# Two-layer attention kernel on 8 cores: second query half of the second attention taken over both key halves at once, masks cast by ScalarE, a new order

## The chip, the cores and the metric

One Trainium2 chip, all 8 cores, one batch element on each core, no exchange between them. The metric is the device time of the slowest core in microseconds. A profile is one execution, read on its slowest core. Engines in the rows: PE is TensorE (PEld its weight loads), DVE is VectorE, ACT is ScalarE, POOL is GpSimd, SP is SyncE, which only issues DMAs here.

## The reference, cut to what matters

```python
x = x + _layernorm(_L0_attn_ref(_layernorm(x), Wq, Wk, Wv, Wo))   # 8 heads of 64, rotary, causal, T = 1024
x = x + _layernorm(_L0_ffn_ref(_layernorm(x), ...))               # second attention: 8 heads of 16, no mask
# inside _L0_ffn_ref
attn = jnp.einsum('bhqk,bhkd->bhqd', softmax(einsum('bhqd,bhkd->bhqk', q, k) * scale), v)
# widths of the projections in and out shrink by token quarter: 128, 64, 32, 16 columns
```

Each core has 1024 tokens of 128 features. The second attention is full: each query sees all 1024 keys, and its logits are so large that a maximum has to be subtracted before the exponential.

## The kernel before, in words

The tokens are two halves of 512 (four tiles of 128). The first attention goes in eight steps (four pairs of heads for each half). Each step makes its rotated q and k (`rot`: PE, then a product on VectorE, then a sum on GpSimd), splits them into a rounded part (ScalarE) and a rest (VectorE) (`split`), stacks these by DMA (`stack`), takes row maxima on PE and VectorE (`max1`), carries them by a small transpose (`top1`) and a DMA into the operand, and then computes scores, exponentials and value products (`unit1`, `pv1`).

The second attention has query half a, key half b and head group g (two groups of four heads). For each block (a, b, g):

- `max2` (L1073, L1513): 16 matmuls of 128x512 on PE, each followed by one maximum reduction on VectorE.
- `top2` (L1077, L1193, L888): a small transpose of those maxima, a negating copy on ScalarE, and one DMA that writes them as a row of the stacked q operand (`qs`), so that the score matmul subtracts them.
- `unit2` (L966, L1132): 16 score matmuls of 128x512, each followed by one exponential on ScalarE.
- `pv2` (L982): four times four value matmuls, summed over the four key tiles in one of two banks `O[g]`.
- `oev` (L1179): the bank is copied out by ScalarE.

Since each block had its own maximum, `finish(a)` joins the two key halves: `wts` (L1520 to L1523, L1174) makes the two weights from the maxima, `o2T` (L903, L1530 to L1540) transposes each of the four copied banks on PE, and VectorE multiplies by the weight, adds the two, takes the reciprocal of the sum column and multiplies. `aoT`, `resid`, `fproj`, the last norm, `add` and `store` follow.

The causal mask of the first attention is added by a matmul against constants: `kmask` with the identity `identr` for the scores (L940), `qmask` with the same identity for the maxima (L1026). Both are made once at the start, in `masks` (L1494 to L1504), four instructions of VectorE.

No engine's order is written out by hand. `list_schedule` (L458) takes every item with its path over engines (`PATH`), its durations (`TIME` L203, `time_of` L240), its latencies, the landing times of the loads (`LANDED` L214) and what it needs (`needs` L279), and puts them in order by the length of what is behind them plus a table of pulls by group (`PULL` L577). From that come the order on each engine, the use of the six banks of the ring, and every semaphore count. `BLOCKS2` (L81) fixes the order of score blocks among themselves: before it is a, then b, then g. In `masks`, `TIME` has 1.0 us.

The ring has six banks; a `max2` or `unit2` matmul waits for a free one (`free_bank` L906). Stacked q and k of half 1 lie where the first attention's operands were, so they are made only after its last steps.

Of the kernel before, what the change touches and what calls it, by code (L numbers as in the profile page):

```python
# [19 lines left out]
ALU = mybir.AluOpType  # L20
# [60 lines left out]
BLOCKS2 = [(a, b, g) for a in range(2) for b in range(2) for g in range(GROUPS)]  # L81
# [85 lines left out]

def finish(c):
    return ([("wts", c)] + [("o2T", c, g, b) for g in range(GROUPS) for b in range(2)]
            + [("aoT", c), ("resid", c), ("fproj", c)] + norm_of("f", c) + [("add", c), ("store", c)])  # L170
# [4 lines left out]
OEVS = [("oev",) + k for k in BLOCKS2]  # L175
MAX2 = [i for k in BLOCKS2 for i in maxima2(*k)]
# [29 lines left out]
    "recip": (1.72,), "scale": (0.61,), "oproj": (3.6,), "x1": (0.61,),  # L206
    "xnT": (0.44, 0.68), "proj2": (0.9, 1.1, 0.75, 5.0), "v2p": (0.9, 0.61), "max2": (0.23, 0.6),
    "top2": (0.22, 0.17, 0.5), "oev": (0.49,), "wts": (0.6, 0.2), "o2T": (0.44, 1.1), "aoT": (0.44, 0.49),
    "resid": (1.6, 0.8), "fproj": (0.9, 0.47), "add": (0.65,), "store": (0.5,), "clear": (4.3, 0.5), "masks": (1.0,),
# [5 lines left out]
    (("stats", "x", 0), "V"): 4.9, (("stats", "x", 1), "V"): 7.9, (("y0T", 0), "P"): 6.0, (("wsplit", 0), "A"): 7.4,  # L215
    (("wsplit", 1), "A"): 13.2, (("wsplit", 4), "A"): 13.9, (("masks",), "V"): 14.1, (("rot", 0, "k", 0), "V"): 11.2,
# [7 lines left out]
def path_of(item):  # L224
# [4 lines left out]
    if k == "top1":  # L229
        return "VPAS" if half_of(item[1]) else "PAS"  # L230
    if k == "unit1":
        return "PAG" if item[2] else "PA"
# [7 lines left out]
def time_of(item, engine):  # L240
    k = item[0]
    columns = 2.29e3
    if k == "top1":
        return {"V": 0.1, "P": 0.22, "A": 0.17, "S": 1.3}[engine]
    if k == "stats":
        return 1.4 if engine == "V" else 2.3 if item[1] == "y" else 1.75
    if k == "wsplit" and item[1]:
        return 0.49 if engine == "A" else 1.24
    if k == "norm":
        return 0.8 if engine == "A" else 1.05  # L250
    if k == "normp":
        return 0.75
    if k == "o2T" and engine == "V":
        return 1.8 if item[3] else 0.36
    if k == "unit1":
# [3 lines left out]
        return {"P": own, "A": 0.06 + (c1 - c0) / 1200, "G": 0.95 if len(groups) == 2 else 1.24}[engine]  # L259
# [19 lines left out]
def needs(item):  # L279
# [69 lines left out]
    if k in ("max1", "max2", "top1", "top2"):  # L349
        family = maxima1(item[1]) if k[-1] == "1" else MAX2  # L350
        at = family.index(item)
        if k == "max1":
            out["P"] += [(("stack", item[1], w), "S") for w in "kq"]
            if item[1] == 0:
                out["P"].append((("masks",), "V"))
        if k == "max2":
            _, a, b, h, _ = item
            out["P"] += [(("proj2", a, "q", h // 4), "S"), (("proj2", b, "k", h // 4), "S")]
# [8 lines left out]
    if k in ("unit1", "unit2"):  # L367
        u = UNIT_AT[item]
        out["P"].append((("top1", item[1]) if k == "unit1" else ("top2",) + item[1:4], "S"))
# [17 lines left out]
    if k in ("pv1", "pv2"):  # L387
# [9 lines left out]
        if k == "pv2" and item[4] == 0:  # L397
            m = BLOCKS2.index(item[1:4])
            out["P"].append((OEVS[m - GROUPS], "A") if m >= GROUPS else (("scale", STEPS - 2 + item[3]), "V"))
# [15 lines left out]
    if k == "o2T":  # L415
        _, a, g, b = item
        out["P"].append((("oev", a, b, g), "A"))
        out["P"].append((("wts", a), "A") if not b else (("o2T", a, g, 0), "V"))
        if g and not b:
            out["P"].append((("o2T", a, 0, 1), "V"))  # L420
        if a and not g and not b:
            out["P"].append((("o2T", 0, GROUPS - 1, 1), "V"))
# [112 lines left out]
ACT_DOES = tuple(k for k in ACT_FREES if k != "oproj") + ("y0T", "wsplit", "split", "oev", "wts", "norm", "resid")  # L535
POOL_TILES = ("normp", "resid")
DVE_DOES = tuple(k for k in DVE_FREES if k != "sum1") + ("stats", "split", "recip", "scale", "x1", "proj2", "wts", "add", "masks")
DVE_FREE_RUNNING = ("recip", "max1", "max2", "rot", "split", "proj2", "top1")
LINKS = {"stats": 1, "wts": 1, "masks": 2}


def increments(item):
# [15 lines left out]
    if k in DVE_DOES or (k == "top1" and half_of(item[1])) or item in (("norm", "proj", 0), ("norm", "proj", 1), WSPLITS[0]):  # L558
# [11 lines left out]
    links = 3 * item[3] if k == "o2T" else LINKS.get(k, 0)  # L570
# [7 lines left out]
    "V 0": -9.2, "V 1": 5.1, "V 2": -7.2, "V 3": 16.9, "V 4": -35.8, "V 5": -67.1, "V 6": 8.3, "V 7": -8.8,  # L578
# [1042 lines left out]
```

## Time and profile before

| | us |
|---|---|
| median of 3 runs | 336.41 (335.49 to 336.88) |
| the profiled execution, time | 336.91 |
| its span on the slowest core (core 6) | 334.1 |
| spans of the eight cores | 330.8 to 334.1 |
| PE busy | 294.1 (88%) |
| VectorE busy | 235.2 (70%) |
| ScalarE busy | 155.9 (47%) |
| GpSimd busy | 154.6 (46%) |

The span is from the first to the last instruction of the core; the 2.8 us between it and the time lie outside the instructions. Busy shares are means over stages in which different engines set the pace, so the stages have to be read one by one: the start (to about 40 us), the first attention (to about 190 us), the passage to the second (to about 240 us), the second attention (to 317.5 us), and the last chain. PE's busy time includes modelled ends of pipelined matmuls.

### The profile page before, as it was taken

To read this page: it belongs to the slowest core of one execution; us is meant where nothing else is said; L and a number is where in the kernel's file an instruction comes from. 1 tells how busy PE (TensorE), PEld (TensorE's weight loads), DVE (VectorE), ACT (ScalarE), POOL (GpSimd) and SP (SyncE) were. 2 spreads that over 40 slices of the span, in tenths; PEclk is the share of its full clock that TensorE was granted. 3 is DMA by queue.
4 is the path that set the end of the run, shared out by engine and by line. 5 is a ranking of instruction groups with operands and counts; after the bars stand their busy time and mean duration, and the time that the engine had idled before them with its cause. 6 is when DMAs were issued, how large, how long until landed. Compare 5 with 4: busy or idle time off the path is not lost.

```text
span 334.1 us, 6676 instructions; the slowest of 8 cores (330.8 to 334.1 us)
## 1 busy us (share of the span) xinstructions
PE 294.1 (88%) x1602; PEld 187.7 (56%) x1602; DVE 235.2 (70%) x426; ACT 155.9 (47%) x307; POOL 154.6 (46%) x219
## 2 busy tenths in 40 slices
PE   4639999989999999989899987888999999999950
PEld 4538887758686775755565462553444545454340
DVE  5474797768999689759466746957778879764153
ACT  2324333421353036353352355546576675776912
POOL 7774449547467779999979933100000000000014
PEclk9996999999999999999999999959999999999995
DMA  5936778440610072413200022043200000000002
GB/s 127 283 82 159 174 171 207 116 94 2 144 49 1 14 177 64 105 25 73 57 0 3 4 72 57 8 97 89 64 2 2 4 0 1 3 2 3 0 0 63
DMA packets 15259, 21.68 MB, mean 65 GB/s; under 512 B 3244, under 2 KB 6764, under 8 KB 15224
## 3 DMA queue, kind: packets, MB, share of 16 engines
q1 hardware_dynamic: 15224, 21.27, 26.6%
q8 instruction: 15, 0.25, 0.3%
q14 instruction: 20, 0.16, 0.2%
HBM read 3.81 MB, written 0.52 MB: 13 GB/s over the span
## 4 chain that ended last, share of the span: by engine, by line
PE 62%; DVE 9%; issue 8%; SPq 7%; POOL 6%; DMA 4%; ACT 3%; DVEq 0%; POOLq 0%; ACTq 0%
PE ring L966 9%; PE ring L1073 8%; PE attn L982 8%; SPq L850 6%; PE ring L1010 6%; PE attn L956 5%; PE ring L1022 5%; PE ring L936 4%; PE ring L937 3%; PE ring L1044 2%; DMA x<-x_dram 2%; PE ring L999 2%; PE ring L1055 2%; PE ring L1026 2%; POOL probs L1262 2%
## 5 line engine op out<-in xcount | busy, mean ns | idle before, releaser
L1132 ACT ACTIVATE probs<-ring 128x512 f32<-128x512 f32 (+1 forms) x208 | 107.6, 589 | 75.6 <-PE ring L966 26.5
L1513 DVE TENSOR_REDUCE mx<-ring 128x1 fp32r<-128x512 f32 x128 | 79.7, 682 | 29.1 <-PE ring L1073 28.9
L1262 POOL TENSOR_TENSOR probs<-probs 128x256 f32<-128x256 f32 (+2 forms) x64 | 58.2, 925 | 12.9 <-ACT probs L1132 9.6
L1301 POOL TENSOR_SCALAR var<-moments 128x4 f32<-128x4 f32 x10 | 2.3, 234 | 127.5 <-DVE moments L1397 127.1
L1458 DVE TENSOR_REDUCE mx<-ring 128x1 f32<-128x512 f32 x64 | 33.6, 579 | 6.2 <-PE ring L1022 6.1
L1280 POOL TENSOR_TENSOR rqk<-rtmp 128x256 f32<-128x256 f32 x32 | 26.0, 821 | 22.8 <-DVE rtmp L1435 20.6
L982 PE MATMUL attn<-probs,v 128*32 128x512 f32 x256 | 34.1, 604 | 2.3 <-ACT probs L1132 2.3
L956 PE MATMUL attn<-probs,v 128*64 128x512 f32 (+3 forms) x192 | 34.9, 495 | 0.0
L1473 DVE RECIPROCAL ot<-ring 128x256 f32<-128x256 f32 x16 | 27.3, 1735 | 7.5 <-PE ring L1037 7.4
L1435 DVE TENSOR_TENSOR rtmp<-ring,rope 128x512 f32<-128x512 f32 x32 | 21.8, 686 | 11.0 <-PE ring L1010 9.8
L936 PE MATMUL ring<-steps,k 128*128 128x512 f32 (+2 forms) x64 | 23.7, 370 | 0.1
L1010 PE MATMUL ring<-y0t,qs 128*128 128x256 f32 x64 | 19.9, 311 | 3.5 <-DVE qs L1445 2.1
L937 PE MATMUL ring<-steps,k 128*128 128x512 f32 (+2 forms) x64 | 22.9, 358 | 0.0
L1022 PE MATMUL ring<-k,steps 128*128 128x512 f32 (+2 forms) x64 | 22.8, 374 | 0.0
L1142 ACT CAST hilo<-rqk 128x512 fp32r<-128x512 f32 x16 | 9.9, 619 | 25.7 <-POOL rqk L1280 18.4
L956 PEld LDWEIGHTS attn<-probs,v 128*64 128x64 f32 x192 | 12.1, 136 | 15.4 <-issue 13.3
L1255 POOL TENSOR_TENSOR probs<-probs 128x384 f32<-128x384 f32 (+1 forms) x16 | 18.7, 1175 | 0.9 <-ACT probs L1132 0.5
L1010 PE MATMUL ring<-y0t,wqk_lo 128*128 128x256 f32 x64 | 19.0, 296 | 0.0
L1010 PE MATMUL ring<-qs 128*128 128x256 f32 x64 | 18.9, 295 | 0.0
L1451 DVE TENSOR_TENSOR hilo<-rqk,hilo 128x512 fp32r<-128x512 f32 x16 | 14.9, 930 | 4.5 <-ACT hilo L1142 4.3
L940 PE MATMUL ring<-kmask,identr 128*128 128x256 f32 x64 | 17.9, 280 | 0.0
L1026 PE MATMUL ring<-qmask,identr 128*128 128x256 f32 x64 | 17.4, 280 | 0.0
(133 smaller groups left out, 545.9 us busy)
## 6 DMA issues: line engine op xcount, KB each, us to landing
steps<-hilo SPq DMA_DIRECT2D x24, 256.0 KB, 3.4
steps<-hilo SPq DMA_DIRECT2D x24, 128.0 KB, 3.4
k<-hilo SPq DMA_DIRECT2D x8, 256.0 KB, 3.8
steps<-hilo SPq DMA_DIRECT2D x32, 64.0 KB, 2.0
rope<-rope_in_dram SPq DMA_DIRECT2D x2, 512.0 KB, 8.9
k<-hilo SPq DMA_DIRECT2D x8, 128.0 KB, 3.4
k<-hilo SPq DMA_DIRECT2D x16, 64.0 KB, 2.0
qs<-hilo SPq DMA_DIRECT2D x16, 64.0 KB, 2.0
```

Of the source, the lines that this page charges most:

```text
L936: mm(d, kx[:, 0, key], q[:, 0, m0:], start=True, stop=False)
L937: last = mm(d, kx[:, 1, key], q[:, 1, m0:], start=False, stop=True)
L956: last = mm(O[n % 2][D1 * h:D1 * h + D1, q0:], v1[:, kb, (2 * p + h) * D1:(2 * p + h + 1) * D1], probs[:, SLOT_OF[u], c0:c0 + HALF - q0], ...
L966: mm(s[:, :], ks[b][:, 4 * g + h, kb * P:(kb + 1) * P], qs[a][:, 4 * g + h, :], start=True, stop=True).then_inc(s_ready, 1)
L982: last = mm(O[g][32 * h:32 * h + 32, :], v2[:, HT * b + kb, 4 * g + h, :], probs[:, SLOT_OF[u], :], start=(kb == 0), stop=(kb == HT - 1), ...
L1010: last = mm(m[:, part * HALF // 2:(part + 1) * HALF // 2], ws[:, p, "qk".index(w), part, :], y[:, t0:t0 + HALF // 2], start=(k3 == 0), sto ...
L1022: last = mm(m[:, 0:multiplied], qq[:, n % NQ, h, 0, qb * P:(qb + 1) * P], keys(n, h, b)[:, 0, 0:multiplied], start=True, stop=True)
L1132: nc.scalar.activation(probs[:, SLOT_OF[u], c0:c1], bank_of(item)[:, c0:c1], ACT.Exp, scale=SCALE1 if item[0] == "unit1" else SCALE2).then ...
L1262: add(a[:, q0:], a[:, q0:], probs[:, SLOT_OF[u], c0:c0 + HALF - q0], ALU.add).then_inc(sum_done, 1)
L1458: last = V.tensor_reduce(dst, m[:, 0:w], AX_X, ALU.max)
L1473: last = V.reciprocal(ot[:, pair_of(n), cols], bank_of(("sum1", n))[:, cols])
L1513: last = V.tensor_reduce(mx2[:, a, b, HT * h + qb:HT * h + qb + 1], m[:, :], AX_X, ALU.max)
```

## The change

- `BLOCKS2` puts the second query half in another order: (1, 0, g) and (1, 1, g) are neighbours. For a = 1 a group's maxima are taken over both key halves (32 `max2`), VectorE joins them in one new instruction (`top2` on VectorE), and one `top2` for each group writes the common maximum with two DMAs, one for each key half's row. So `top2` falls from four to two for a = 1, with four DMAs as before.
- For a = 1 the value products of both key halves are summed in one bank: 8 `pv2` in a row without a restart. `oev` falls from four to two, `wts` 1 is gone, and `o2T` falls from four to two; on VectorE it is a reciprocal and a product that read the bank of the ring.
- `masks` moves to ScalarE and is two casts. The maxima's mask matmul takes `kmask` as the stationary operand and a padded identity as the moving one, so `qmask` and its two instructions are gone.
- `TIME`, `time_of`, `LANDED` and the whole of `PULL` have new figures, so the order on every engine is another one. The first half (a = 0) of the second attention is computed as before.

```diff
-BLOCKS2 = [(a, b, g) for a in range(2) for b in range(2) for g in range(GROUPS)]
+BLOCKS2 = [(0, b, g) for b in range(2) for g in range(GROUPS)] + [(1, b, g) for g in range(GROUPS) for b in range(2)]
...
+def maxima_of_both(a, g):
+    return [("max2", a, b, h, qb) for b in range(2) for h in range(4 * g, 4 * g + 4) for qb in range(HT)] + [("top2", a, 1, g)]
...
-    return ([("wts", c)] + [("o2T", c, g, b) for g in range(GROUPS) for b in range(2)]
+    return ([("wts", c)] * (1 - c) + [("o2T", c, g, b) for g in range(GROUPS) for b in range(c, 2)]
...
-    "masks": "V", "consts": "G", "blank": "G", "mark1": "S",
+    "masks": "A", "consts": "G", "blank": "G", "mark1": "S",
...
-                    sp.dma_start(qs[a][row:row + 1, 4 * g:4 * g + 4, :].bitcast(F32),
-                                 mrow2[:, TOPS2.index(item) % 2, :].bitcast(F32)).then_inc(maxrow2[a, b, g], 16)
+                    for half_b in range(2) if a else (b,):
+                        row = TERMS + 32 * half_b
+                        sp.dma_start(qs[a][row:row + 1, 4 * g:4 * g + 4, :].bitcast(F32),
+                                     mrow2[:, TOPS2.index(item) % 2, :].bitcast(F32)).then_inc(maxrow2[a, b, g], 16)
...
-                              start=(kb == 0), stop=(kb == HT - 1), skip_group_check=True)
+                              start=(kb == 0 and (a, b) != (1, 1)), stop=(kb == HT - 1 and (a, b) != (1, 0)),
+                              skip_group_check=True)
...
-                        last = mm(m[:, multiplied - 2 * P:multiplied], identr[:], qmask[:, at:at + 2 * P],
+                        last = mm(m[:, multiplied - 2 * P:multiplied], kmask[:, P:2 * P], ipad[:, at:at + 2 * P],
...
+                if k == "masks":
+                    act.wait_ge(mask_loaded, 16)
+                    act.wait_ge(ident_loaded, 16)
+                    act.wait_ge(masks_zeroed, 2)
+                    nc.scalar.copy(identr, ident[:])
+                    nc.scalar.copy(kmask[:, P:2 * P], mask32[:]).then_inc(evac_done, 1)
+                    return
...
+                if k == "top2":
+                    _, a, b, g = item
+                    dve.wait_ge(vec_done, after("vec_done", ("max2", a, b, 4 * g + 3, HT - 1)))
+                    cols = slice(4 * HT * g, 4 * HT * (g + 1))
+                    last = V.tensor_tensor(both[:, cols], mx2[:, a, 0, cols].bitcast(F32), mx2[:, a, 1, cols].bitcast(F32),
+                                           ALU.max)
...
-                if k == "masks":
-                    dve.wait_ge(mask_loaded, 16)
-                    dve.wait_ge(ident_loaded, 16)
-                    dve.wait_ge(masks_zeroed, 2)
-                    V.tensor_copy(identr[:], ident[:])
-                    V.tensor_copy(kmask[:, P:2 * P], mask32[:]).then_inc(link, 1)
-                    ch.wait()
-                    V.tensor_scalar(mask32[:], mask32[:], -1.0, MASKED, ALU.mult, ALU.add).then_inc(link, 1)
-                    ch.wait()
-                    last = V.scalar_tensor_tensor(out=qmask[:, P:2 * P], in0=ident[:], scalar=-MASKED, in1=mask32[:],
-                                                  op0=ALU.mult, op1=ALU.add)
...
+                    o = m[:, :].rearrange("p (t h d) -> p t h d", t=HT, h=4)
+                    dst = xn[:, tiles(a), 64 * g:64 * g + 64].rearrange("p t (h d) -> p t h d", h=4)
+                    if a:
+                        V.reciprocal(rz[:], o[:, :, :, D2]).then_inc(link, 1)
+                        ch.wait()
+                        V.tensor_tensor(dst, o[:, :, :, 0:D2], rz[:].unsqueeze(3).to_broadcast([P, HT, 4, D2]), ALU.mult)\
+                            .then_inc(vec_done, 1)
+                        return
```

## Rows read from the trace of the kernel before

**Rows 1.** The profile's busy time: engine, us, share of the span, instructions.
```profile
PE 294.1 (88%) x1602; PEld 187.7 (56%) x1602; DVE 235.2 (70%) x426; ACT 155.9 (47%) x307; POOL 154.6 (46%) x219
```

**Rows 2.** The chain of waits, 17 to 24 us: start, us, what.
```profile
17.17 0.85 DVE identr L1498
18.01 0.72 DVE kmask L1499
...
18.82 1.14 DVE mask L1501
...
20.06 0.30 DVE qmask L1503
...
22.04 1.03 POOL rqk L1280
23.07 1.23 POOL wv_lo L1267
```

**Rows 3.** The timeline, 22 to 26 us: in brackets, idle time before and its releaser.
```profile
22.03 1.04 POOL L1280 TENSOR_TENSOR rqk<-rtmp 128x256 f32<-128x256 f32 x1 [2.17 <-DVE rtmp L1435]
...
24.44 0.77 PE L999 MATMUL ring<-qs,y0t 128*128 128x512 f32 x1 [5.39 <-POOL wv_lo L1267]
...
25.07 0.62 ACT L1142 CAST hilo<-rqk 128x512 fp32r<-128x512 f32 x1 [5.72 <-POOL rqk L1280]
```

**Rows 4.** Windows: length, PE, PEld, DVE, ACT, POOL busy, granted clock, DMA share, GB/s.
```profile
19.04:24.44 5.40, 0.01 (x2) 0.04 (x1) 4.45 (x7) 0.30 (x1) 3.23 (x4) 0.93 0.18 39
24.44:30.40 5.96, 5.96 (x19) 5.09 (x20) 1.67 (x2) 2.20 (x4) 3.64 (x4) 0.50 0.79 183
```

**Rows 5.** Windows of the second attention, same columns.
```profile
222.90:240.90 18.00, 16.94 (x74) 7.97 (x73) 14.31 (x23) 10.67 (x21) 0.00 (x0) 0.94 0.36 86
240.90:267.10 26.20, 25.94 (x128) 12.93 (x128) 21.85 (x39) 17.36 (x35) 0.00 (x0) 1.00 0.01 3
267.10:301.60 34.50, 34.48 (x183) 17.20 (x181) 27.48 (x46) 24.61 (x49) 0.00 (x0) 1.00 0.01 1
```

**Rows 6.** Groups of VectorE, 222.9 to 267.1 us: busy, mean ns, idle before.
```profile
L1513 DVE TENSOR_REDUCE mx<-ring 128x1 fp32r<-128x512 f32 x55 | 34.5, 683 | 10.4 <-PE ring L1073 10.2
```

**Rows 7.** The chain of waits, 288 to 292 us.
```profile
288.32 1.04 PE attn L982 x8
289.36 1.13 PE ring L966 x4
290.50 0.69 PE ring L1073 x3
```

**Rows 8.** The timeline at three starts: maxima (0,1), scores (0,1), scores (1,0).
```profile
222.90 1.89 DVE L1513 TENSOR_REDUCE mx<-ring 128x1 fp32r<-128x512 f32 x3 [3.13 <-PE ring L1073]
...
240.94 0.96 PE L966 MATMUL ring<-qs,steps 128*128 128x512 f32 x2
...
267.35 0.39 PE L966 MATMUL ring<-steps,k 128*128 128x512 f32 x1
```

**Rows 9.** The timeline, 300 to 307 us: last maxima, their transpose, row and use.
```profile
300.31 1.29 DVE L1513 TENSOR_REDUCE mx<-ring 128x1 fp32r<-128x512 f32 x2 [0.85 <-PE ring L1073]
...
302.95 0.39 PE L1077 MATMUL ring<-ident,mx 128*16 128x128 f32 x2
...
303.90 0.50 SPq L888 DMA_DIRECT2D steps<-mrow  x1
...
306.72 0.71 PE L966 MATMUL ring<-steps 128*128 128x512 f32 x2 [0.69 <-DMA steps<-mrow]
```

**Rows 10.** The chain of waits, 317 to 322 us.
```profile
317.50 0.59 PE ring L903 x4
318.09 1.04 PE ring L1093 x8
...
320.09 0.45 DVE rope L1530
320.63 0.45 DVE rope L1535
```

More of the change, by code:

```diff
@@ L174 @@
     ("pv2", a, b, g, kb) for a, b, g in BLOCKS2 for kb in range(HT)]
-OEVS = [("oev",) + k for k in BLOCKS2]
-MAX2 = [i for k in BLOCKS2 for i in maxima2(*k)]
+OEVS = [("oev",) + k for k in BLOCKS2 if k[:2] != (1, 0)]
+MAX2 = [i for k in BLOCKS2 if not k[0] for i in maxima2(*k)] + [i for g in range(GROUPS) for i in maxima_of_both(1, g)]
 HALVES = [i for c in range(2) for i in take_in(c) + values(c) + between(c) + project2(c) + finish(c)]
@@ L230, in path_of @@
         return "VPAS" if half_of(item[1]) else "PAS"
+    if k == "top2" and item[1]:
+        return "VPAS"
     if k == "unit1":
@@ L258, in time_of @@
         own = sum(2 * (HALF - m0) / columns + MASK1 * (kb >= HT * half_of(item[1])) for kb, _, _, m0 in groups)
-        return {"P": own, "A": 0.06 + (c1 - c0) / 1200, "G": 0.95 if len(groups) == 2 else 1.24}[engine]
+        return {"P": own, "A": 0.06 + (c1 - c0) / 1200, "G": 1.25}[engine]
     if k == "pv1":
@@ L368, in needs @@
         u = UNIT_AT[item]
-        out["P"].append((("top1", item[1]) if k == "unit1" else ("top2",) + item[1:4], "S"))
+        out["P"].append((("top1", item[1]) if k == "unit1" else top_of(*item[1:4]), "S"))
         if u:
@@ L398, in needs @@
             m = BLOCKS2.index(item[1:4])
-            out["P"].append((OEVS[m - GROUPS], "A") if m >= GROUPS else (("scale", STEPS - 2 + item[3]), "V"))
+            if item[1:3] != (1, 1):
+                out["P"].append((("oev", 0, item[1], item[3]), "A") if m >= GROUPS
+                                else (("scale", STEPS - 2 + item[3]), "V"))
             out["P"].append((("v2p", item[2]), "V"))
@@ L417, in needs @@
         out["P"].append((("oev", a, b, g), "A"))
-        out["P"].append((("wts", a), "A") if not b else (("o2T", a, g, 0), "V"))
+        if not a:
+            out["P"].append((("wts", a), "A") if not b else (("o2T", a, g, 0), "V"))
         if g and not b:
             out["P"].append((("o2T", a, 0, 1), "V"))
-        if a and not g and not b:
-            out["P"].append((("o2T", 0, GROUPS - 1, 1), "V"))
+        if a:
+            out["P"].append((("o2T", 0, GROUPS - 1, 1) if not g else ("o2T", a, 0, 1), "V"))
     if k == "v2p":
@@ L569, in increments @@
         out["cleared"] = H2
-    links = 3 * item[3] if k == "o2T" else LINKS.get(k, 0)
+    links = (1 if item[1] else 3 * item[3]) if k == "o2T" else LINKS.get(k, 0)
     if links:
@@ L1015, in job @@
                     if n == 0:
-                        pe.wait_ge(vec_done, after("vec_done", ("masks",)))
+                        pe.wait_ge(evac_done, after("evac_done", ("masks",)))
                     if (h, qb, b) == (0, 0, 0):
@@ L1138, in split @@
                 k = SLOT_AT[item]
-                act.wait_ge(rope_done, after("rope_done", ("rot", n, w, 1)))
+                act.wait_ge(rope_done, after_all("rope_done", [("rot", n, w, x) for x in range(2)]))
                 if k >= 2:
```

70 lines of the change are left out of this document (38 added, 32 removed), and 53 rows, old and new, of the table PULL.

## The prediction, made before the changed kernel ran

> **What bounds the kernel now.** I began with the busy shares: PE has work for 88% of the span and no other engine for more than 70% [rows 1], so PE's own work counts wherever PE is full, and the rest is a question of where it is not. Then the chain of waits, stage by stage. Three places matter.
>
> At the start the chain does not run through PE. It runs through the four mask instructions of VectorE, 0.85 + 0.72 + 1.14 + 0.30 = 3.0 us, then through a rotated product (not shown), GpSimd's sum of 1.03 us, its rest of the value weights of 1.23 us, and only then to PE's first value projection at 24.44 [rows 2, 3]. The timeline shows who was held up: PE idle for 5.39 us, GpSimd for 2.17, ScalarE for 5.72 [rows 3]. The windows show what follows: late in the gap the granted clock fell, and for the next 5.96 us PE was busy without a break at 0.50, the lower of its two levels (1.2 of 2.4 GHz) [rows 4].
>
> In the second attention PE is full: 25.94 of 26.20 us and 34.48 of 34.50 us busy [rows 5]. The chain shows its pace: four value matmuls with their fill about 1.0 us, four scores 1.13, a maximum about 0.23 [rows 7]. VectorE is close behind: 27.48 of 34.50 us, and in the stretch from 222.9 to 267.1 it was idle for 10.4 us before its reductions, nearly all of it waiting for PE to supply one [rows 6]. So PE sets the pace, and VectorE has a reserve of a fifth.
>
> At the end, after the last value product, a chain of small steps over ScalarE, PE, VectorE and GpSimd runs with everything else idle [rows 10].
>
> **The change, part by part.** The sum is made against the profiled execution (336.91, span 334.1, 2.8 outside); that is 0.5 above the median of 336.41. I take the difference worked out there and subtract it from the median. A change below 0.5%, 1.7 us, can't be told from none here.
>
> *Masks.* Four instructions leave VectorE, 3.0 us of the chain [rows 2]. ScalarE gets two casts of 128x128; the nearest row is its cast of 128x512 at 0.62 us [rows 3], so both together take at most 1.2 and fit in the 5.72 us for which it idles. That cover is the whole of their price; put ahead of the first `split` they would cost up to 1.2. What is late next is GpSimd: once VectorE is on time, GpSimd's queue runs without its gap of 2.17 us [rows 3] and ends that much earlier, and PE's first value projection with it. Bounds: nothing, if the lead is lost again before the first attention is done, and the full 3.0. I take 2.2, because after VectorE the chain stands on GpSimd, and that row is its idle time. From 24.44 on PE is full or nearly so, so the lead should carry. The maxima's mask matmul swaps its operands and keeps its shape: nothing. The `memset` is as long as before: nothing.
>
> *PE work of the second half.* Two `top2` (0.39 each, L1077 in [rows 9]) and two `o2T` (0.59 each [rows 10]) are gone: 0.8 + 1.2 = 2.0 us, all of it in the full stretch. The value products are as many as before; only restarts differ: nothing.
>
> *ScalarE and SP.* Two `oev`, the weights and two small copies leave ScalarE; it is not on the chain in the full stretch: nothing. The DMAs of the maxima stay four, but the two of one group now stand one behind the other on SP, 0.50 us more for the second [rows 9].
>
> *The wait that the change adds.* Before, the first score of the second half needed 16 of its maxima, now 32. VectorE starts on the (0,1) maxima at 222.90 [rows 8]. It must reduce 32 of those and 32 new ones before the first second-half row. At 683 ns that is 43.7 us, plus about 2.3 of other work (21.85 + 14.31 busy [rows 5], less 34.5 in reductions [rows 6], is 1.7, and the edges): 268.9 at the earliest. From the last reduction (end 301.60) to the score that used its row (306.72) it took 5.1 us [rows 9]; with VectorE's new small instruction (between nothing and the 0.45 of a 128x272 one [rows 10]; I take 0.3) and the second DMA's 0.5 this is 5.9. So the first second-half score can start at 274.8. If instead VectorE keeps its present pace (55 reductions in 44.2 us, 0.80 each) it is 222.9 + 51.4 + 5.9 = 280.2.
>
> What has PE to do until then? It came to the second half at 267.35 [rows 8]. Nine more maxima (64 less 55) are 2.1 us; eight of the next group while the row travels are 1.9; the joins of the first half that now may come early (three `o2T` at 0.59, `aoT` as long, `fproj` 1.04 [rows 10]) are 3.4. That fills it to 274.8. So PE's stall lies between 0 (best order) and about 5 (present pace); what queues behind the waiting score on PE are only maxima, and VectorE has those to wait for. I take 2.0, nearer the lower end, because the first idle stretch, 3.7 us of VectorE before 240.9 [rows 5], can be filled by an order that gives it maxima first. On the other side, the present wait for the last row, 0.69 us idle [rows 9], should go, as the last maxima are now due 32 scores before the end instead of 16: 0.7 less.
>
> *The last chain.* For the last `o2T` VectorE had two instructions that are gone, the product with the weight and the addition, 0.45 each [rows 10] with a step of 0.54 from start to start: 1.1 us less. The reciprocal and the product now read the bank; the multiply before them did that already at 0.45, so I give this nothing. Bounds: nothing, and 2.1 if the 1.04 of `fproj`, which PE put ahead of the last `o2T`, are out of the way too.
>
> **Sum:** 2.2 + 2.0 - 2.0 + 0.7 + 1.1 = 4.0 us less. Median 336.4 - 4.0 = 332.4.
>
> **The rivals.**
>
> *The clock holds at the start.* PE's gap shrinks from 5.4 to some 3.2 us. The clock fell only late in the gap: 0.93 is its mean in there [rows 4]. If it doesn't fall, the 5.96 us at half rate take half: 3.0 more, 329.4. For it: the fall comes at the end of the gap. Against it: the time is that of the slowest of eight cores, and one fall is enough. The Trainium skill ("TensorE: Matmul & The Clock Gate", "What's actually happening") says that the low rate is the default and that recent activity lifts it; by that rule a shorter gap can keep the rate, and the trace agrees so far that the rate fell in a gap.
>
> *The lead is swallowed.* The 2.2 us at the start may be lost to GpSimd and VectorE work in the first attention, or the new order may lose them elsewhere: 334.6. If ScalarE's masks wait behind its first `split`s and hold the first maxima, the start is as slow as before: the change's mask part would not do what it says. The same time.
>
> *VectorE's lead is not there.* This one ends slower. The place is the first score of block (1,0,0). If it waits for the maxima as at the present pace, PE stalls 5 instead of 2: 3.0 more. A gap of that size let the clock fall once [rows 4], and PE then works 6 us at half: 3.0 more. The second group, (1,0,1), has its own wait: its first score needs 32 more reductions, which at 0.80 from 274.3 end at 299.9, and 5.9 us: 305.8. PE gets there at 280.2 plus eight times 1.13 + 1.04 plus 32 maxima of 0.23 [rows 7], 304.9: 0.9 more. Together 332.4 + 6.9 = 339.3. It decides from the point where that first score starts more than 5 us later than the last (0,1) value product. For it: 20% reserve is all that VectorE has; only six banks stand between the engines. Against it: 8 us of idle VectorE before that point. By the same section of the skill idle time alone brings the low rate back, which is what would make this stall dear.
>
> **How the numbers follow.** Forecast case 0.44 (its own range 330.5 to 334.5), clock holds 0.20, lead swallowed or masks without effect 0.23 (two thirds of it within 0.5%, some of it faster as 334.6 stands on the edge), VectorE late 0.13. Faster 0.64, same 0.23, slower 0.13. The range is 328.5 to 339.0: the low end is the clock case with the last chain's better bound, the high end most of the VectorE case; that leaves out about 1.5 in 10.
>
> **What would show it.** Right: the chain near 20 us without VectorE's masks; GpSimd's idle gap below 1 us; PE's first value projection near 22.2; two `top2` and two `o2T` fewer and PE still full from about 240 to the end of the value products, which come about 3 us sooner; the last chain shorter by two VectorE steps. Wrong: PE waiting for the row of (1,0,0) by more than 2 us, a granted clock below 1.00 between 240 and 310, VectorE above 95% busy until then, or the first value projection still at 24.

## The result, and the profile after

The changed kernel takes 337.94 us (median of 10 runs), the kernel before 336.57 beside it: ratio 1.0044, 95% interval 1.0028 to 1.0061. That is 1.5 us slower, with an interval that leaves out no change, but inside the half per cent that the prediction called no change; 4.0 us of gain had been forecast. The profiled execution has a span of 336.2 us, against 334.1. Some executions of every kernel are several per cent longer, with the cores of one die at a lower granted clock; every time and ratio here is from the others, and `e4`, `e6`, `e7` and `e8` have times and no ratio because only one such execution of the kernel before stands beside them.

First the busy line of the page, which answers to [rows 1]:

```profile
PE 297.7 (89%) x1590; PEld 188.8 (56%) x1590; DVE 226.3 (67%) x415; ACT 154.7 (46%) x304; POOL 154.9 (46%) x219
```

PE has 12 instructions fewer in the records (two `top2`, two `o2T`) and is busy 3.6 us longer. The windows below show where it works at the lower clock; the kernel before has such stretches too, at other places. VectorE is busy for 8.9 us less.

**The start**, against [rows 2, 3]. The timeline, 14.5 to 24 us:

```profile
17.11 0.29 ACT L1181 CAST ipad<-ident 128x128 fp32r<-128x128 f32 x1
17.31 0.29 ACT L1182 CAST kmask<-mask 128x128 fp32r<-128x128 f32 x1
...
19.64 1.71 POOL L1294 TENSOR_TENSOR wv_lo<-probs,qs 128x512 fp32r<-128x512 f32 x1
...
21.49 0.76 PE L1017 MATMUL ring<-qs,y0t 128*128 128x512 f32 x1 [2.23 <-POOL wv_lo L1294]
```

The masks are two casts of 0.29 us on ScalarE. GpSimd's `wv_lo` follows without VectorE in the chain, and the first value projection starts at 21.49 instead of 24.44: 2.95 us earlier. Windows of the gap and of what follows, against [rows 4] (the granted clock stands behind the five busy times):

```profile
19.25:21.49 2.24, 0.01 (x1) 0.03 (x1) 2.06 (x3) 0.58 (x1) 2.24 (x3) 0.76 0.18 37
21.49:27.20 5.71, 5.71 (x20) 5.03 (x21) 2.09 (x4) 1.26 (x3) 3.39 (x4) 0.50 0.60 141
27.20:30.00 2.80, 2.80 (x19) 2.55 (x18) 1.28 (x2) 2.12 (x4) 1.07 (x2) 1.00 0.81 171
```

The gap is 3.2 us shorter and the clock fell all the same, to 1.2 of 2.4 GHz for 5.7 us.

**The passage to the second attention.** No row of before answers to this stretch, because the prediction expected nothing of it. The lead of 3 us ends here. The last sum matmul of the first attention (`sum1`) starts at 186.9 us in both kernels; by then the new one has 3.9 us of projections behind it that before still has to do, and three maxima and a row fewer. From there it falls behind. The timeline, 187 to 204 us:

```profile
187.94 1.15 PE L1091 MATMUL ring<-k,qs 128*128 128x512 f32 x3
...
188.39 3.36 DVE L1506 RECIPROCAL ot<-ring 128x256 f32<-128x256 f32 x2
...
191.92 0.69 DVE L1511 TENSOR_TENSOR ot<-attn,ot 128x512 f32<-128x512 f32 x1 [0.17 <-DVE ot L1506]
...
192.76 6.25 PE L1062 MATMUL ring<-wo_sb,ot 128*128 128x128 f32 x32 [3.67 <-DVE ot L1511]
...
199.43 0.27 ACT L1220 ACTIVATE mrow<-ring 16x128 fp32r<-16x128 f32 x1 [17.10 <-PE ring L1096]
...
203.26 0.70 PE L982 MATMUL ring<-qs,k 128*128 128x512 f32 x2 [0.97 <-DMA qs<-mrow]
```

The same stretch of the kernel before:

```profile
187.95 2.58 PE L1055 MATMUL ring<-rope,w2d_sb 128*128 128x256 f32 x8
190.46 1.35 PE L1063 MATMUL ring<-w2v_sb,rope 128*128 128x128 f32 x8
191.74 1.92 PE L966 MATMUL ring<-qs,k 128*128 128x512 f32 x6
193.78 3.81 PE L1044 MATMUL ring<-wo_sb,ot 128*128 128x128 f32 x32
```

VectorE's last reciprocals start at the same time in both (188.39 and, in the kernel before, 188.19). Before, two projections and six scores of the second attention cover them on PE. In the new order these projections were done earlier, and little is left to cover with. PE has three maxima's matmuls, then idles for 3.67 us until VectorE has scaled the last output; the 32 matmuls of the output projection then take 6.25 us instead of 3.81; ScalarE has stood idle for 17.10 us; and the first score of block (0,0) starts at 203.3 instead of 191.7. Windows:

```profile
188.00:192.70 4.70, 1.09 (x4) 0.42 (x3) 4.53 (x5) 0.00 (x0) 4.70 (x11) 0.83 0.02 3
192.70:199.10 6.40, 6.34 (x34) 6.20 (x34) 2.90 (x5) 0.00 (x0) 1.50 (x4) 0.59 0.00 0
```

The granted clock falls in PE's idle time (mean 0.83) and stays low under the projection (mean 0.59). The Trainium skill ("TensorE: Matmul & The Clock Gate", "What's actually happening") says that the low rate is the default and recent activity lifts it; by that rule an idle PE is paid for twice, and the trace agrees: 3.67 us idle and 2.4 us more for the same 32 matmuls. Before's order pays such a price as well, later: in the kernel before the granted clock is 0.92 from 222.0 to 240.9, where in the new one it is 1.00 from 226.1 to 242.1 (windows below). In the profiled executions the eight cores' mean clock over the whole span is 0.962 in the new kernel and 0.957 in the one before. So the low clock at this place does not by itself make the new order the slower one.

**The second attention**, against [rows 5, 8]. Windows from the first (0,1) maxima to the first (0,1) score, from there to the last score, and the rest, for the kernel before and after:

```profile
222.00:240.90 18.90, 17.81 (x75) 8.77 (x75) 14.31 (x23) 11.57 (x22) 0.00 (x0) 0.92 0.35 85
240.90:314.50 73.60, 72.61 (x377) 35.85 (x377) 52.27 (x93) 52.42 (x106) 0.00 (x0) 1.00 0.01 2
314.50:334.10 19.60, 7.21 (x50) 4.30 (x48) 8.39 (x31) 5.01 (x11) 5.34 (x12) 0.74 0.09 27
```

```profile
226.10:242.10 16.00, 15.11 (x66) 7.01 (x64) 14.33 (x24) 8.69 (x16) 0.00 (x0) 1.00 0.25 62
242.10:318.20 76.10, 73.42 (x378) 36.68 (x379) 53.82 (x103) 51.96 (x103) 2.50 (x6) 1.00 0.05 12
318.20:336.20 18.00, 5.81 (x34) 3.00 (x32) 2.94 (x13) 3.97 (x8) 2.49 (x6) 0.67 0.05 15
```

The stretch is entered 4.1 us late. It makes up 2.9 up to the first (0,1) score, as nine scores and a value product of (0,0,1) already lie behind it, and loses 2.5 up to the last score: 76.1 us instead of 73.6, with PE idle for 2.7. The stall that was forecast at block (1,0,0) did not come. From 242.1 to its first score at 274.1 PE was busy for 31.4 of 32.0 us and VectorE for 30.5 (windows, rows below). The loss comes later, where VectorE runs out of maxima and PE waits for ScalarE.

```profile
242.10:274.10 32.00, 31.44 (x152) 15.82 (x152) 30.51 (x54) 19.00 (x37) 0.00 (x0) 1.00 0.07 19
274.10:290.50 16.40, 16.19 (x76) 8.24 (x76) 14.19 (x24) 10.82 (x21) 0.00 (x0) 1.00 0.00 1
290.50:318.20 27.70, 25.79 (x152) 12.62 (x153) 9.12 (x27) 22.14 (x46) 2.50 (x6) 1.00 0.04 11
```

PE's waits from 240 to 320 us (waited for, us in total, times, longest):

```profile
PE attn L999 <- ACT probs L1151: 1.9, 4, 0.7
PE ring L982 <- DVE mx L1535: 0.2, 1, 0.2
```

**The last chain**, against [rows 10]:

```profile
322.17 0.64 PE ring L919 x4
322.86 0.05 issue
322.97 0.27 DVE rz L1551
323.33 0.44 DVE xn L1553
```

The product with the weight and the addition are gone. From the end of the last value product to the end of the last addition it is 12.15 us (321.36 to 333.51) instead of 13.87 (317.50 to 331.37).

### The profile page after: what moved, and what is told of

Its sections match the earlier page's. It is cut to its first block, busy times and chain, and to the rows that moved or that the text cites. A ratio compares the mean times of both kernels' runs of the same rounds, so it can differ in the third digit from the quotient of the medians.

```text
span 336.2 us, 6606 instructions; the slowest of 8 cores (332.5 to 336.2 us)
## 1 busy us (share of the span) xinstructions
PE 297.7 (89%) x1590; PEld 188.8 (56%) x1590; DVE 226.3 (67%) x415; ACT 154.7 (46%) x304; POOL 154.9 (46%) x219
## 3 DMA queue, kind: packets, MB, share of 16 engines
HBM read 3.81 MB, written 0.52 MB: 13 GB/s over the span
## 4 chain that ended last, share of the span: by engine, by line
PE 73%; DMA 6%; issue 5%; DVE 5%; SPq 4%; POOL 3%; ACT 2%; POOLq 0%; DVEq 0%; ACTq 0%
PE ring L982 11%; PE ring L1091 10%; PE attn L999 9%; PE attn L972 8%; PE ring L952 5%; PE ring L1028 5%; PE ring L953 4%; PE ring L1040 4%; DMA ot<-wqk_dram 3%; PE ring L1062 3%; PE ring L1073 3%; PE ring L1017 2%; PE ring L956 2%; ACT probs L1151 2%; PE ring L1055 2%
## 5 line engine op out<-in xcount | busy, mean ns | idle before, releaser
L1151 ACT ACTIVATE probs<-ring 128x512 f32<-128x512 f32 (+1 forms) x208 | 108.7, 590 | 85.8 <-PE ring L982 33.7
L1535 DVE TENSOR_REDUCE mx<-ring 128x1 fp32r<-128x512 f32 x128 | 78.6, 683 | 16.8 <-PE ring L1091 16.7
L1289 POOL TENSOR_TENSOR probs<-probs 128x256 f32<-128x256 f32 (+3 forms) x64 | 58.5, 931 | 8.6 <-ACT probs L1151 4.5
L999 PE MATMUL attn<-probs,v 128*32 128x512 f32 x256 | 34.5, 608 | 2.5 <-ACT probs L1151 2.5
L1307 POOL TENSOR_TENSOR rqk<-rtmp 128x256 f32<-128x256 f32 x32 | 24.7, 786 | 19.1 <-DVE rtmp L1462 18.8
L956 PE MATMUL ring<-kmask,ipad 128*128 128x256 f32 x64 | 17.9, 280 | 0.0
L1044 PE MATMUL ring<-ipad,kmask 128*128 128x256 f32 x64 | 17.5, 280 | 0.0
L952 PEld LDWEIGHTS ring<-steps,k 128*128 128x128 f32 x64 | 12.0, 188 | 8.4 <-issue 6.7
```

The source lines that it names most:

```text
L952: mm(d, kx[:, 0, key], q[:, 0, m0:], start=True, stop=False)
L999: last = mm(O[g][32 * h:32 * h + 32, :], v2[:, HT * b + kb, 4 * g + h, :], probs[:, SLOT_OF[u], :], start=(kb == 0 and (a, b) != (1, 1)), ...
L1151: nc.scalar.activation(probs[:, SLOT_OF[u], c0:c1], bank_of(item)[:, c0:c1], ACT.Exp, scale=SCALE1 if item[0] == "unit1" else SCALE2).then ...
L1289: add(a[:, q0:], a[:, q0:], probs[:, SLOT_OF[u], c0:c0 + HALF - q0], ALU.add).then_inc(sum_done, 1)
L1535: last = V.tensor_reduce(mx2[:, a, b, HT * h + qb:HT * h + qb + 1], m[:, :], AX_X, ALU.max)
```

## The experiments

"Before's order" and "after's order" are those of the two kernels; the first part reaches to the first (0,1) maxima. Where an order was not a planner's own, it was written out as a list of items for each engine:

```diff
-ORDER, BANK_AT, BEFORE_IN_BANK, EXPECTED = list_schedule()
+ORDER, BANK_AT, BEFORE_IN_BANK, EXPECTED = replay({e: [ALL[int(i)] for i in v.split()] for e, v in GIVEN.items()})
```

"Laid out anew" means such a list for the second part, got by moving items of the planner's list as long as its own durations gave an earlier end. "Separate" is the old scheme with one maximum for each block, "joint" the new one. Each kernel has a second part laid out for itself, so two kernels that share a scheme and differ in the first part also differ in the order behind it; whether that matters is looked up below. The intervals of the ratios are 0.15 to 0.35% to each side, so a difference of two of them is uncertain by about 1 us.

**Masks alone.** `e1_masks_only`: before with its masks on ScalarE.

```diff
-    "masks": "V", "consts": "G", "blank": "G", "mark1": "S",
+    "masks": "A", "consts": "G", "blank": "G", "mark1": "S",
```

> The kernel before, every engine in its order, with the masks alone moved to ScalarE (behind the cast of the value weights). Theory A (the lead of the start is swallowed by GpSimd's chain of row sums before the end of the first attention): first value projection near 21.5 instead of 24.4, last sum matmul of the first attention near 187 as before, time within 0.7 us of the kernel before. Rival B (PE carries the lead through): last sum matmul near 185, 2 to 3 us faster.

Measured 333.7 us, ratio 0.9893 (0.9871 to 0.9915): 3.6 us faster. First value projection at 22.4 (before 24.4), last sum matmul of the first attention 183.4 (186.9), first (1,0) score 262.9 (267.4). The lead carries to the end and even grows, from 2.0 us at the first value projection to 3.5 at the last sum; where the 1.5 in between arise is not shown. It was not swallowed by GpSimd or VectorE.

**After's order up to the first (0,1) maxima, then before's.** `e2_first_after`: as e1, with such a list.

> The kernel before (second attention joined as before) with masks on ScalarE; all engines in the changed kernel's order up to the first maxima of key half 1, from there on in the order of the kernel before. Theory C (the new order of the passage, not the joint maximum, costs the time: scores of (0,0,0) only after the projection out, clock falls in the gap): output projection about 6 us long, first (0,1) maxima near 226, 2 to 4 us slower than before. Rival D (the loss arises only in the second query half's new scheme): within 1 us of the kernel before.

Measured 342.9, ratio 1.0172 (1.0152 to 1.0191), without a single joint maximum: 9.4 us slower than e1, and 5.8 slower than the kernel before, more than either theory had. So the loss needs no joint scheme. It includes what a second part costs that was planned for another entry; e10 below takes that out.

**Half of VectorE's reductions.** `e3_after_narrow` (in after) and `e4_before_narrow` (in before):

```diff
-                    last = V.tensor_reduce(mx2[:, a, b, HT * h + qb:HT * h + qb + 1], m[:, :], AX_X, ALU.max)
+                    w = HALF // 2 if a else HALF
+                    last = V.tensor_reduce(mx2[:, a, b, HT * h + qb:HT * h + qb + 1], m[:, 0:w], AX_X, ALU.max)
```

> The changed kernel with each maximum of the second query half taken over 256 of its 512 columns, so 64 reductions cost VectorE about 0.35 instead of 0.68 us; everything else stays (the maxima are then not the true ones). Theory E (VectorE delivers the second half's maxima too late): first score of (1,0,0) 4 us or more earlier, 2 to 4 us faster than the changed kernel. Rival F (PE's own work and the order set it, VectorE does not matter): less than 1 us faster.

> The kernel before with each maximum of the second query half taken over 256 of its 512 columns (the maxima are then not the true ones). The control to the same edit on the changed kernel, which gained about 1.1 us. Theory E (only the joint scheme is short of VectorE time): less than 0.5 us faster than the kernel before. Rival: as much as there.

Measured 1.0011 (0.9992 to 1.0030) for after, 1.1 us less than after itself, with the first (1,0,0) score at 274.7, no earlier than after's 274.1. Before with the same edit took 335.7 and 336.4, about 0.6 less than without. Halving these reductions is worth about a microsecond at most in either kernel. They do not hold the missing 5.5.

**Shorter sums on GpSimd.** `e5_after_short_sums`: in after, for steps 6 and 7.

```diff
-                    add(a[:, q0:], first[:, q0:], src[:, 0:HALF - q0], ALU.add).then_inc(sum_done, 1)
+                    q1 = HALF if n < 6 else q0 + P
+                    add(a[:, q0:q1], first[:, q0:q1], src[:, 0:q1 - q0], ALU.add).then_inc(sum_done, 1)
```

> The changed kernel with GpSimd's row sums of the last two steps of the first attention taken over 128 of up to 512 columns (the sums are then incomplete). Theory A (GpSimd's sums set the end of the first attention): last sum matmul 3 to 5 us earlier, time 2 to 4 us shorter than the changed kernel. Rival: PE's own queue sets it, less than 1 us.

Measured 1.0019 (1.0003 to 1.0035), 0.8 us less than after. The last sum matmul came at 187.5 (186.9 in after), no earlier: GpSimd's sums did not set the end of the first attention.

**A repair by hand.** `e6_after_early_scores`: in after, the (0,0,0) maxima and their row before the end of the first attention, six scores ahead of the output projection.

> The changed kernel with one stretch of its order put by hand: all maxima of block (0,0,0) and their row go ahead of the last steps of the first attention, and six of its scores go ahead of the output projection of half 1. Theory C (the passage's order costs 3 to 5 us): ScalarE no longer idle for 17 us, clock stays up at the projection, 3 to 5 us faster than the changed kernel, so 0.98 to 0.99 of the kernel before. Rival G (the first attention's order and the joint scheme cost it, and what is won in the passage is waited for later): less than 1 us faster.

Measured 338.7 to 340.1, no better than after. The scores did come early (194.1 instead of 203.3), but the waits moved. PE's waits, 180 to 204 us, of this kernel:

```profile
PE ring L1209 <- DVE mx L1648: 3.1, 1, 3.1
PE ring L1095 <- DMA qs<-mrow: 2.7, 1, 2.7
PE ring L1204 <- DVE mx L1648: 1.0, 1, 1.0
```

A reading of this stretch alone did not say how to mend it. Theory C failed here, and rival G stood.

**The two parts crossed.** Four kernels, all with masks on ScalarE and the second part laid out anew: `e7_joint_on_first` (before's first part, joint), `e8_two_values` (before's, separate), `e9_first_after_joint` (after's, joint), `e10_first_after_two` (after's, separate). `e18_two_values_again` is e8 once more.

> The joint maximum and the one-bank value sums of the changed kernel and its masks, but every engine in the order of the kernel before up to the first maxima of key half 1, and after that an order laid out anew for the joint scheme. To be held against e1 (same first part, separate maxima). Theory H (the joint scheme itself is worth nothing or costs, because its first second-half score waits for 32 maxima and PE has too little to do): 0 to 3 us slower than e1. Rival I (the joint scheme saves its 2 us of PE work and 1 us of the end once the order is good): 2 to 3 us faster than e1.

> e1 (separate maxima, masks on ScalarE, first part in the order of the kernel before) with the order after the first maxima of key half 1 laid out anew in the same way as for e7. It shows what a new order alone is worth there. Theory H: within 1 us of e1 or up to 2 us faster. Rival (order is worth more than the scheme): more than 2 us faster than e1.

> The changed kernel (joint scheme, masks on ScalarE) with its own order up to the first maxima of key half 1 and from there on an order laid out anew in the way of e7. Held against e7, which differs in the first part's order alone (331.0 us), and against the changed kernel, which differs in the second part's order alone (about 338). Theory J (the changed kernel's order of the first part costs about 5 us by itself): 335 to 337. Rival K (its first part is as good, the loss lies in its second part's order): 330.5 to 332.

> As e9 with the separate maxima of the kernel before (masks on ScalarE). Held against e8 (328.6 us), which differs in the first part's order alone, and against e9, which differs in the scheme alone. Theory J: 333 to 335, and 2 to 3 us faster than e9, as e8 is 2.4 faster than e7. Rival K: 328 to 330.

> The fastest kernel so far again (separate maxima, masks on ScalarE, first part as before, second part laid out anew), nothing left out: 328.6, ratio 0.977. If it falls above 0.980 the earlier median was luck and the cost of the joint scheme is under 1.5 us.

| first part | separate maxima | joint maxima |
|---|---|---|
| before's order | 328.6 (e8); again 329.7, 0.9776 (0.9757 to 0.9795) | 331.0 (e7) |
| after's order | 334.7, 0.9954 (0.9925 to 0.9982) | 337.4, 1.0031 (1.0007 to 1.0054) |

After's first part costs 1.78% of 337, 6.0 us, with separate maxima (0.9954 less 0.9776) and 6.4 with joint ones (337.4 less 331.0, measured on different occasions). The joint scheme costs 2.5 on the one first part and 2.6 (1.0031 less 0.9954) on the other. The two add up within the uncertainty, so they are two causes. Laying the second part out anew, with separate maxima, gives 3.9 (0.9893 to 0.9776). After's own second part is as good as e9's within 0.4 us. Without e8 one would have been misled: e7 alone is 2.7 us faster than e1, as rival I had it, and all of that and more is the new order.

Is it the first part's order, or the second part that was laid out behind it? From the first (0,1) score to the end of the last value product it takes 75.5 us in e8 (235.7 to 311.2), 75.4 in e18 and 75.8 in e10 (240.0 to 315.8). In the profiled executions e10 is 4.4 us longer than e18, and 4.1 of them are there at the first (0,1) score. So the order behind that point explains at most some 0.4 us.

The planner's durations do not show the loss reliably. With the kernels' own `TIME` the computed end (`EXPECTED`) of e10 lies 4.0 us behind that of e8 (308.0 and 304.1), but that of e9 2.4 ahead of e7 (312.0 and 314.4), where the chip measured it 6.4 behind.

**Where in the first part.** Three kernels with separate maxima that change from one first-part order to the other: `e15_switch_at_125` (before's order up to about 134 us of the trace, then e10's), `e16_switch_back_at_125` (after's up to the same place, then e8's), `e17_switch_at_150` (before's up to about 163 us, then e10's). The numbers in the labels are the planner's times.

> Separate maxima, masks on ScalarE. Every engine does the first part in the order of the kernel before up to the maxima of row 6 of the first attention, then everything else in the order of the kernel after's first part with the second part laid out anew (the kernel that measured 0.9954). Nothing is left out. Theory 'late': the 6 us arise behind this point, where the new order puts recips behind second-half maxima and brings the scores of block (0,0) some 15 us later; then this is as slow as the kernel it ends like, 334.5 (ratio 0.994). Rival 'early': they arise before it (GpSimd's and VectorE's work in the first rows); then this is as fast as the kernel it starts like, 328.5 to 330 (ratio 0.976 to 0.981).

> The other way round: the order of the kernel after up to the same place in the first attention, then the order of the kernel before's first part and the second part laid out anew (the kernel that measured 328.6). Nothing is left out. 'Late': 328.5 to 330 (0.976 to 0.981), with the last sum of attention 1 near 183 us. 'Early': 334.5 (0.994), with that sum near 187 to 189.

> As the first of these three, switched some 25 us later, at the first maxima of the second attention, before the last value products of the first. 'Late' in the narrow sense (only the recips and the scores of (0,0) around the first output projection of the second half matter): still 334.5 (0.994). If the loss arises between the two places (rows 6 and 7 of the first attention): 328.5 to 331 (0.976 to 0.984) here and 0.994 in the first run.

Measured 0.9890 (0.9867 to 0.9912), 0.9838 (0.9808 to 0.9868) and 0.9929 (0.9902 to 0.9956). Against e18's 0.9776: after's order up to 134 us costs 2.1 us, after's order behind it 3.8, together 5.9 of the 6.0. Taken from 163 us on alone it costs 5.2, more than the 3.8 from 134 us on; the two differ by little more than their uncertainty, and their profiled executions have the first (0,1) score at the same time (239.9 and 239.7, against 235.9 in e18 and 236.6 in e16). So the larger part lies behind 163 us, and neither pure theory holds: some 2 us arise earlier. Windows 120 to 150 and 180 to 204 us, for e17 and e8 also 204 to 222, first of e16, then of e17, then of e8:

```profile
120.00:150.00 30.00, 26.90 (x141) 17.89 (x140) 23.13 (x45) 15.10 (x31) 26.71 (x38) 1.00 0.28 66
...
180.00:204.00 24.00, 20.66 (x122) 12.02 (x122) 14.54 (x30) 11.49 (x22) 13.43 (x30) 1.00 0.19 46
```

```profile
120.00:150.00 30.00, 28.66 (x150) 18.09 (x150) 23.32 (x45) 14.27 (x29) 28.75 (x42) 1.00 0.30 72
...
180.00:204.00 24.00, 18.63 (x90) 13.01 (x88) 15.90 (x30) 2.20 (x5) 15.72 (x28) 0.86 0.03 8
204.00:222.00 18.00, 16.91 (x78) 8.32 (x78) 11.67 (x27) 14.80 (x30) 3.86 (x9) 0.91 0.05 13
```

```profile
120.00:150.00 30.00, 28.74 (x143) 18.05 (x140) 23.51 (x43) 14.27 (x28) 28.87 (x41) 1.00 0.27 64
...
180.00:204.00 24.00, 20.54 (x121) 11.16 (x116) 14.22 (x33) 11.48 (x23) 13.83 (x30) 1.00 0.19 46
204.00:222.00 18.00, 16.53 (x50) 11.20 (x51) 12.51 (x21) 8.72 (x18) 1.06 (x4) 0.66 0.20 49
```

The early loss sits in 120 to 150 us, where e16 has PE busy for 26.90 us and e17 and e8 for 28.7. The late one sits in 180 to 204 us: e17 has about 2 us less PE work there, a clock of 0.86, and ScalarE 2.2 us busy instead of 11.5. The clock does not tell the two orders apart: e8 has its low stretch just behind, 0.66 from 204 to 222 where e17 has 0.91. All kernels that end the first part in after's order (e2, e9, e10, e15, e17 and after itself) show the same wait there. PE's waits of e17, 180 to 204 us:

```profile
PE ring L1157 <- DVE ot L1598: 3.7, 1, 3.7
...
PE ring L1186 <- DVE mx L1622: 0.5, 1, 0.5
```

e8 and e16 do not have it; what they have in this stretch is two waits for ScalarE's exponentials, 2.3 and 2.4 us in all.

**What the joint scheme costs.** VectorE's part: `e11_joint_narrow` and `e12_two_narrow`, the edit of e3 in e7 and in e8. ScalarE's part: `e13_joint_short_exp` and `e14_two_short_exp`, in the same two:

```diff
                 c0, c1 = exp_columns(GROUPS1[half_of(item[1])][item[2]]) if item[0] == "unit1" else (0, HALF)
+                if item[0] == "unit2" and item[1]:
+                    c1 = HALF // 2
```

> e7 with the second query half's maxima taken over 256 of 512 columns (not the true ones). Theory L (what the joint scheme loses against e8 is a wait for VectorE): at least 2 us faster than e7, and more than the same edit gains on e8. Rival M (it is lost at the end, where ScalarE's exponentials set the pace after the last maxima): less than 1 us faster, as on e8.

> e8 with the same edit, the control of e11. Theories L and M alike: less than 1 us faster than e8, as VectorE is not what its scores wait for.

> The joint scheme on the first-part order of before (the kernel at 331.0), with ScalarE's exponentials of the second query half of attention 2 over 256 of 512 columns; the other half of their probabilities is left out (old values are multiplied). 64 exponentials get about 0.2 us shorter. Theory 'ScalarE holds the end': from the last maxima on the chain score, exponential, value product is ScalarE's; this kernel gains 2 us or more (329.0 or less) and the same edit on separate maxima at most 1. Rival 'PE holds it' (the first score of the second half is 6 us late and PE's matmuls behind it take what they take): both gain the same, 0 to 0.8.

> The same edit on the kernel with separate maxima (328.6); the same part is left out. 'ScalarE holds the end': 327.8 to 328.6, as maxima lie between the scores almost to the end. Rival: the same gain as in the joint kernel.

Measured for the narrow pair 0.9819 (0.9792 to 0.9846) and 0.9767 (0.9733 to 0.9802): 330.4 and 328.8, so 0.6 us less than e7 and nothing less than e8, and a wait for VectorE as the main cost (theory L) falls. For the pair with short exponentials 0.9754 (0.9735 to 0.9773) and 0.9737 (0.9715 to 0.9759), medians of 328.8 both. That is 0.9 less than e18, measured beside them. It is 2.2 less than e7, but e7 was measured on another occasion, when e8's kernel took 328.6 and not 329.7; with that 1.1 added the gain over e7 is about 3.3, an estimate. With ScalarE relieved the joint scheme costs 0.6 us by the ratios instead of 2.5, which can't be told from nothing. PE's waits from 264 to 318 us, of e7, then e13:

```profile
PE attn L1112 <- ACT probs L1264: 2.7, 6, 0.7
...
PE ring L1032 <- ACT v L1318: 0.8, 1, 0.8
```

```profile
PE attn L1112 <- ACT probs L1266: 0.5, 2, 0.3
```

In e8 the same wait is 0.2 us, once. That ScalarE is what makes the scheme dear is thus shown. How it comes to that is read from the traces: in the joint scheme the last row must be there 32 scores before the end instead of 16, so the last maxima come at 285.9 us (e7) instead of 295.0 (e8). Behind them stand little but scores, exponentials and value products, and in that stretch PE waits for ScalarE. Windows from the first (0,1) score to the last score, e7, then e8:

```profile
236.00:311.80 75.80, 73.58 (x387) 36.90 (x388) 53.12 (x102) 52.40 (x104) 2.50 (x6) 1.00 0.02 5
```

```profile
235.70:308.20 72.50, 71.66 (x383) 36.61 (x382) 54.12 (x97) 53.59 (x107) 0.00 (x0) 1.00 0.01 2
```

e7 takes 3.3 us longer here and gets 1.3 back behind it. Of the 3.3, 1.4 are idle time of PE and 1.9 its work: the missing `top2` and `o2T` are outweighed, in part by a value product and the `fproj` of the first half (about 1 us each), which stand in this stretch in e7 alone. So even with ScalarE relieved the scheme wins nothing, where 2.0 us of saved PE work and 1.1 of the last chain had been forecast. Why stays open.

**The best version** is e8: 328.6 and 329.7 us, ratio 0.9776. It has before's first part, its masks on ScalarE, separate maxima, and the second part laid out anew.

## Why the prediction was wrong

Forecast 332.4, measured 337.9. The range of 328.5 to 339.0 holds it; "faster" was wrong.

- **Masks: right in mechanism, too small.** Forecast 2.2 us, bounds nothing and 3.0; e1 measured 3.6 (2.9 to 4.3) on its own. PE started 2.95 us earlier in after and 2.0 in e1, so the step's price, GpSimd's idle time, fits the start of e1; what came on top arose behind it. The cover (ScalarE idle) held: two casts of 0.29 us.
- **The new order: the failed step.** The prediction reasoned from "From 24.44 on PE is full or nearly so, so the lead should carry", and gave the new `TIME`, `LANDED` and `PULL` no price outside the second half. No reason stood there for a new order to cost nothing. With before's order the lead carried (e1). After's first part costs 6.0 us, more than the whole lead, and more than the 5.5 us between forecast and result; the larger part lies behind 163 us, about 2 us before 134. The "lead is swallowed" rival named "the new order" as a place, but with a price of 2.2 and no mechanism. The part of it that spoke of GpSimd and VectorE falls (e1, e5).
- **PE's work that is gone: gone, but no gain came of it.** The records are 12 fewer, as forecast. But the stretch between the first (0,1) score and the last score did not get shorter; it has 73.42 us of PE work instead of 72.61, as `aoT` and `fproj` of the first half moved into it, and 1.7 us more idle time. From the first (0,1) score to the end PE is busy for 79.2 us instead of 79.8.
- **The stall at the first score of (1,0,0): not there as a wait.** Forecast 2.0 of PE idle; it was busy for 31.4 of 32.0 us up to then. PE was covered by maxima and by joins (`o2T`, `aoT`, `fproj`), as the step's lower bound had it. Its place was right in another sense: VectorE was 95% busy up to that score. The step also had VectorE too slow: it multiplied 64 reductions by their mean of 683 ns, though records of neighbours overlap (the same row has 34.5 us busy for 55, 0.63 each [rows 6]). In after the 64 and the work between them took 42.7 us (226.55 to 269.27) instead of at least 46.0, and the score followed 4.8 us later instead of 5.9. That the last maxima then come early was counted as a gain (0.7, the last row's wait). It is what exposed ScalarE, for which the prediction said that "it is not on the chain in the full stretch". The terms for the scheme add up to a gain of 1.8 (2.0 - 2.0 + 0.7 + 1.1); measured was a loss of 2.5. This is the second step that failed.
- **The last chain: right.** Forecast 1.1, bounds nothing and 2.1; measured 1.7.
- **The clock.** The rival that it holds at the start fell: it dropped there again. It dropped at the output projection at 192.8 us too, where nobody had looked, for 2.4 us; but before's order has its own low stretch some 20 us later, so this is not shown to be part of the 6.0.
- **VectorE's lead.** This rival ended slower, but by a stall that did not happen; halving VectorE's reductions of the second half gave 1.1 us.
- **Not in the sum at all:** a new order of the second part is worth 3.9 us with separate maxima, and after has most of that.

Worked out from the ratios: masks -3.6, first-part order +6.0, joint scheme +2.6, second part's new order -3.9, after's distance from e9's +0.4: together +1.5. This is one path from before to after in five steps, so the sum has to come out and proves nothing; each step is uncertain by about 1 us.

**What stays open.** Which items of the first-part order cost the 6 us. The wait at the output projection (3.7 us idle in every kernel with that order, and 1.6 to 2.5 at the lower clock) is read from the traces. Moving it by hand (e6) brought others: 3.1 us for a maximum and 2.7 for a row. Before's order has waits and a low clock of its own in this passage, so how much of the 3.7 and 2.4 is net loss is not shown. No kernel mends only that wait and gains. For the 2 us between 120 and 150 us PE's waits in after are three of about 1 us (the norm's output from GpSimd, the scaling and a maximum on VectorE), and none was tried by itself.

## What to carry to other kernels

When a change comes with a new table of costs for its planner, it is two changes: run the change on the old order first, and price the new order as a part of its own (here 6.0 us lost in a region that the edit doesn't touch, and 3.9 won in another). A scheme that takes one kind of work forward to make another cheaper leaves the tail to what remains, so ask which engine holds the pace there; here a scheme that takes 2 us of work from PE lost 2.5 us, and most of the loss went when ScalarE was relieved. Look at what covers the last scaling of a stage ahead of its projection, because an idle TensorE there can be paid for a second time at the lower clock. But compare the clock over the whole passage before it is called the cause: here the faster order had a low stretch as well, 20 us later.

## What was not expected of the hardware

- The clock fell in the shorter gap too: 2.23 us of PE idle in after, with 0.76 as the mean granted clock in it, and 5.71 us at 0.50 behind it, as long as after the gap of 5.39 in the kernel before [rows 4]. So the 3 us that a held clock would have given did not come with a gap of less than half the length.
- A cast of 128x128 took 0.29 us on ScalarE twice, where the two on VectorE took 0.85 and 0.72 of the chain [rows 2]: 3.0 us of four mask instructions became 0.6 us of two.
